# An own order of work for each engine, column halves of the weights, residual in place and two FFN buffers in a decoder kernel

### What is the reference?

```python
# self-attention: 16 heads of 64, a relative bias from 10 basis rows per head
Q, K, V = X @ Wq + bq, X @ Wk, X @ Wv          # (256 -> 1024), split into heads
R = X @ Wr + br                                # (256 -> 16 * 10)
extra = einsum('bhtn,ntp->bhtp', R, D_ntT)     # D[n,t,p] = b_nd[n, t-p], causal
W = softmax(Q K^T / 8 + bias + extra);  x = layernorm(x + (W V) @ Wproj + bproj)
# cross attention: 16 heads of 16, causal, keys and values from ctx
x = layernorm(x + softmax(causal(qh kh^T / 4)) vh @ Wo.T)
# mixture of 8 experts of width 128; gates = softmax of the top 2 router logits, 0 elsewhere
hmid = gelu(einsum('th,eih->tei', x, w_fc))
out = einsum('teh,te->th', einsum('tei,ehi->teh', hmid, w_proj), gates)
x = layernorm(x + out)
```

### Which lines change?

The one step table is replaced by five lists, one for each engine (PE, ACT, DVE, POOL) and one for the DMA queue (SP), in which S, T, W, M (mask), E (exp), I (1/sum), P (copy), N (scaling) and A (output copy) of a slot are items like all others; the loads are items too. Banks of ps_f go round in the order of the PE's list. wq, wk and wv are loaded and split by column halves (half 0 of all three, then half 1) instead of by row halves, and Q, K and V of group 0 wait for the half that they read. The buffers xn, y and ax are gone: x is loaded into x1 and both norms and the first sum work in place there; the second sum and the third norm are in place in x2 (x1 in the last group); the output of cross attention overwrites qx. The hidden layer of the FFN has two buffers hid of its own, and hg two pairs, used in turn, in place of parts of at, qkv and x2_t. Work and sizes of all other instructions are the same.

```diff
-STEPS = {
...
-    -2: ("C/2@0", "XS@1", "Q/1@0 C/3@0"),
-    -1: ("R/2@0", "V/0@0 R/3@0", "RS/2@0 Q/2@0"),
-    0: ("", "", "K/1@0 C/4@0 V/1@0"),
-    1: ("C/5@0 RS/3@0 R/0@1", "C/6@0 K/2@0", "RS/0@1 K/3@0 LDX@0"),
...
+ORDER = {
+    "PE":
+        "R@0 R/1@0 C@0 Q@0 C/1@0 K@0 K/1@0 R/2@0 C/2@0 S/0 R/3@0 C/3@0 Q/1@0 C/4@0 C/5@0 V@0 Q/2@0 S/2 T/0 K/2@0 "
+        "V/1@0 T/1 R@1 C/6@0 K/3@0 C/7@0 KX@0 S/4 W/0 Q/3@0 C@1 T/2 Q@1 C/1@1 K@1 T/3 R/1@1 V/2@0 R/2@1 S/6 T/4 "
...
+    "ACT":
+        "SPLIT@0 SPLIT/1@0 R@0 SPLIT/2@0 SPLIT/3@0 R/1@0 SPLIT/4@0 Q@0 SPLIT/5@0 K@0 K/1@0 SPLIT/6@0 R/2@0 Q/1@0 "
...
+    "DVE":
+        "XS@0 SPLIT@0 CONST@0 RS@0 SPLIT/1@0 XS@1 SPLIT/2@0 C@0 C/1@0 RS/1@0 C/2@0 RS/2@0 SPLIT/4@0 CS@0 C/3@0 "
+        "SPLIT/6@0 M/0 SPLIT/7@0 C/4@0 M/1 SPLIT/8@0 I/0 C/5@0 P/0 I/1 M/2 RS/3@0 SPLIT/9@0 P/1 C/6@0 SPLIT/10@0 "
...
+    "POOL":
+        "XS@0 SPLIT/3@0 XS@1 SPLIT/5@0 N/0 N/1 CS@0 N/2 N/3 N/4 N/5 N/6 N/7 XS@2 CONST@0 N/8 N/9 N/10 N/11 LDX@0 "
...
+    "SP":
+        "LW@0 LBR@0 XS@0 LCO@0 LBQ@0 LTO@0 LW/1@0 LW/2@0 XS@1 LW/3@0 PAD@0 LW/4@0 LW/5@0 LW/6@0 C@0 CS@0 LW/7@0 "
+        "LW/8@0 C/1@0 B@0 C/2@0 B/1@0 C/3@0 B/2@0 C/4@0 LW/9@0 LW/10@0 B/3@0 LWP@0 B/4@0 C/5@0 LW/11@0 LW/12@0 "
...
+def items_of(engine):
+    return [(w.split("@")[0].split("/")[0], int((w.split("@")[0] + "/0").split("/")[1]), int((w + "@0").split("@")[1]))
+            for w in ORDER[engine].split()]
+def banks_of():
+    return {it: j % 3 for j, it in enumerate(it for it in items_of("PE") if it[0] in BANKED)}
...
-        xn = sb("xn", 2 * E)
-        y = sb("y", 2 * E)
...
-        ax = sb("ax", KC * N2)
...
-        hg = [sb(f"hg{j}", 2 * N2, F32R) for j in range(3)]
-        hg_hi, hg_lo = [hg[0], hg[1], x2_t[0]], [hg[2], x2_t[1]]
+        hid = [sb(f"hid{j}", 2 * N2) for j in range(2)]
+        hg = [pair(f"hg{j}", 2 * N2) for j in range(2)]
...
+        def ring(it):
+            return 4 * it[2] + it[1]
         def hidden_of(it):
 
-            m = it[1] % 4
-            return both((at if it[2] < NG - 1 else qkv)[:, m * 512:(m + 1) * 512], it)
+            return both(hid[ring(it) % 2][:, :], it)
+        def low_of(it):
+            return both(hg[ring(it) % 2][1][:, :], it)
+        def high_of(it):
+            return both(hg[ring(it) % 2][0][:, :], it)
 
         def x3_of(g):
 
-            return xn if g < NG - 1 else y
+            return x2_of(g)
...
-        def chunks(src, halves_of, cols, factor):
-            return [(src[k * P:(k + 1) * P], [t[:, k * cols:(k + 1) * cols] for t in halves_of], factor) for k in range(KC)]
...
+        def half(src, halves_of, j, factor):
+            return [(src.rearrange("(k p) n -> p k n", p=P)[:, :, j * 512:(j + 1) * 512],
+                     [t[:, :].rearrange("p (k n) -> p k n", k=KC)[:, :, j * 512:(j + 1) * 512] for t in halves_of], factor)]
...
-        split_w += chunks(wq, wq_s, HD, -1.0 / 8.0) + chunks(wk, wk_s, HD, 1.0) + chunks(wv, wv_s, HD, 1.0)
+        for j in range(2):
+            split_w += half(wq, wq_s, j, -1.0 / 8.0) + half(wk, wk_s, j, 1.0) + half(wv, wv_s, j, 1.0)
...
+                elif what == "LDX":
+                    need(sp, pe["X1T"], g - 1)
+                    need(sp, ev["WO"], g - 1)
+                    if g == 1:
+                        wait_split(sp, NW)
+                    sp.dma_start(x1[g % 2][:, :].rearrange("p (s e) -> p s e", s=2), x_g[g]).then_inc(ld_xn, 16)
...
-            first_use = {"R": 1, "Q": 3, "K": 5, "V": 7, "RT": EARLY + 1, "QX": EARLY + 2, "KX": EARLY + 3, "VX": X_SPLIT,
+            first_use = {"R": 1, "RT": EARLY + 1, "QX": EARLY + 2, "KX": EARLY + 3, "VX": X_SPLIT,
...
+                if g == 0 and n % 2 == 0 and what in ("Q", "K", "V"):
+                    wait_split(te, "QKV".index(what) + 2 + 3 * (n // 2))
...
-                    h = (hg_hi[m % 3], hg_lo[m % 2])
+                    h = hg[ring(it) % 2]
...
-                    need(act, scores["B"], 8 * g)
+                    need(act, pe["WO"], g)
...
-                    if n == 0 and g < NG - 1:
-                        act.wait_ge(pe["WP"], sum(u[0] == "WP" for u in mob_users[:mob_users.index(("MO", 0, g))]))
-                        need(act, h_lo, 4 * g)
-                    elif n == 0:
-                        act.wait_ge(summed["A"], 4 * NG)
+                    if n >= 2:
+                        wait_low(act, n - 2, g)
+                    elif g:
+                        wait_low(act, n + 2, g - 1)
...
-                        need(act, h_lo, 4 * sum(u[0] == "MO" for u in mob_users[:mob_users.index(("WP", 0, g))]))
+                        if g == 0:
+                            wait_split(act, EARLY)
...
+            for it in items_of("ACT"):
+                if it[0] == "E":
+                    exps(it[1])
+                elif it[0] == "A":
+                    av(it[1])
...
-                    nc.vector.tensor_tensor(y[:, :], MOB[:, :], xn[:, :], ALU.add).then_inc(ev["WP"], 1)
+                    nc.vector.tensor_tensor(x1[g % 2][:, :], MOB[:, :], x1[g % 2][:, :], ALU.add).then_inc(ev["WP"], 1)
                 elif what == "WPT":
-                    norm_stats(y, it, 0, ev["WP"])
+                    norm_stats(x1[g % 2], it, 0, ev["WP"])
                 elif what == "LN1":
-                    need(dve, pe["X1T"], g - 1)
-                    need(dve, ev["WO"], g - 1)
-                    if g == 1:
-                        wait_split(dve, NW)
-                    norm_apply(x1[g % 2], y, it, 0)
+                    norm_apply(x1[g % 2], it, 0)
...
-                    m, h = n % 4, hidden_of(it)
-                    hi, lo = (both(t[:, :], it) for t in (hg_hi[m % 3], hg_lo[m % 2]))
                     dve.wait_ge(ev["GB"], 4 * g + n + 1)
-                    if m == 2 and g < NG - 1:
-                        dve.wait_ge(pe["FC"], 4 * g + 4)
-                    if g == NG - 1 and n < 3:
-                        dve.wait_ge(pe["MO"], 4 * g)
-                    elif g < NG - 1 or m == 3:
-                        need(dve, pe["MO"], 4 * g + n - 2)
-                    nc.vector.tensor_copy(hi, h).then_inc(h_hi, 1)
+                    need(dve, pe["MO"], ring(it) - 1)
+                    nc.vector.tensor_copy(high_of(it), hidden_of(it)).then_inc(h_hi, 1)
                     if low_on_dve(n, g):
-                        if m == 3:
-                            dve.wait_ge(pe["MO"], 4 * g + n - 1)
                         dve.wait_ge(h_hi, 4 * g + n + 1)
-                        nc.vector.tensor_tensor(lo, h, hi.bitcast(F32), ALU.subtract).then_inc(h_lo_dve, 1)
+                        nc.vector.tensor_tensor(low_of(it), hidden_of(it), high_of(it).bitcast(F32), ALU.subtract).then_inc(h_lo_dve, 1)
...
```

More of the change, by code:

```diff
@@ L139, in schedule @@
         halves += [("A", g), ("B", g - 1)]
[L140 to L148, removed]
+    return halves + [("B", groups - 1)]
 SPLITS = 7 + 12
@@ L175, in decoder_kernel @@
     assert T == P and E == 2 * P and DQ == 64 and XD == 16 and I == P and NE == 8 and R3 <= P
-    halves, FIRST, END, table = schedule(NG)
+    halves = slot_halves(NG)
     SLOTS = HALF * len(halves)
[L179 to L185, removed]
+    BANK = banks_of()
+    on_pe, on_dve = items_of("PE"), items_of("DVE")
+    mob_users = [it for it in on_pe if it[0] == "WP" and it[1] == 0 or it[0] == "MO" and it[1] == 0 and it[2] < NG - 1]
+    raw_users = [it for it in on_dve if it[0] in ("XS", "CS")]
     def before(users, it):
@@ L456, in load_raw @@
                 sp.dma_start(raw[:, :].rearrange("p (k n) -> p k n", k=KC), src).then_inc(done, 16)
[L458 to L476, removed]
+            def item(it):
+                what, n, g = it
+                if what == "LW":
+                    load_w(n)
+                elif what in ("XS", "CS"):
+                    load_raw(it)
+                elif what == "LBR":
+                    sp.dma_start(br_s[0:R3, :], br[:, :]).then_inc(ld_br, 16)
+                elif what == "LTO":
+                    sp.dma_start(c_s[0][0:R3, :], b_diag[:, :]).then_inc(ld_toep, 16)
+                elif what == "LCO":
+                    sp.dma_start(const[:, :], consts[:, :]).then_inc(ld_const, 16)
+                elif what == "LBQ":
+                    sp.dma_start(bq_s[:, :], bq[:, :]).then_inc(ld_bq, 16)
+                elif what == "PAD":
+                    sp.wait_ge(const_pool, 1)
+                    sp.dma_start(scratch[:, :].rearrange("k (t w) -> t k w", w=ROW)[:, :, 4 * T:ROW],
+                                 c_s[1][:, 0:T].unsqueeze(1).to_broadcast([P, 8, T])).then_inc(pad_w, 16)
+                elif what == "LWP":
+                    sp.dma_start(wp_s[:, :].rearrange("p (c n) -> p c n", n=E),
+                                 wproj.rearrange("(c p) n -> p c n", p=P)).then_inc(ld_wp, 16)
+                elif what == "LWO":
+                    sp.dma_start(wo_s[:, :].rearrange("p (c n) -> p c n", n=E),
```

(165 more changed lines are left out.)

18 lines of the change are left out of this document (5 added, 13 removed), and 131 rows, old and new, of tables (ORDER, STEPS).

### What does the profiler show before the change?

The page is one execution under the profiler, slowest core; times in us unless marked ns, Lnnn a source line. Parts: engine busy times, 40 slices in busy tenths (PEclk is TensorE's granted clock), DMA queues, the critical chain, the costliest instruction groups (busy, mean ns, idle before and its releaser), DMA issues.

```text
span 390.1 us, 8504 instructions; the slowest of 8 cores (374.3 to 390.1 us)
## 1 busy us (share of the span) xinstructions
PE 342.3 (88%) x2864; PEld 308.8 (79%) x2864; DVE 246.7 (63%) x981; ACT 209.4 (54%) x699; POOL 121.4 (31%) x129
## 2 busy tenths in 40 slices
PE   0089699799897889889999999999999979999995
PEld 0089588698796778879887899987889869889994
DVE  1675487736665496487767754667657677758442
ACT  2446367465574267555746874576559434835100
POOL 3233041222424132353321343352414532262102
PEclk9999989589999999999999999999999985999556
DMA  7947585633400023513002214130000000000000
GB/s 200 305 141 207 157 257 170 189 83 131 121 20 1 29 81 110 164 40 97 3 29 78 86 55 109 27 111 29 0 3 2 3 1 29 0 2 3 27 0 27
DMA packets 20055, 30.45 MB, mean 78 GB/s; under 512 B 2230, under 2 KB 9910, under 8 KB 20014
## 3 DMA queue, kind: packets, MB, share of 16 engines
q1 hardware_dynamic: 20014, 29.93, 25.6%
HBM read 19.96 MB, written 9.96 MB: 77 GB/s over the span
## 4 chain that ended last, share of the span: by engine, by line
PE 57%; DVE 13%; issue 9%; DMA 8%; POOL 7%; ACT 5%; SPq 1%; DVEq 0%; POOLq 0%; ACTq 0%
PE ps_f L542 8%; PE ps_f L543 7%; PE ps_f L544 7%; PE ps_mo L587 6%; PE ps_t L745 6%; POOL prob L1280 4%; ACT prob L869 4%; PE ps_s L730 4%; PE ps_mo L573 4%; PE ps_av L774 3%; DMA bias_scratch<-c_s 3%; PE ps_s L573 3%; PE ps_av L768 2%; DMA at<-in_wq 2%; PE ps_f L628 2%
## 5 line engine op out<-in xcount | busy, mean ns | idle before, releaser
L869 ACT ACTIVATE prob<-prob,low 128x128 f32<-128x128 f32 x256 | 99.6, 391 | 72.9 <-DVE low L1180 72.5
L1280 POOL TENSOR_TENSOR prob<-prob,inv 128x512 f32<-128x512 f32 x64 | 68.3, 1067 | 163.0 <-DVE inv L1189 162.9
L1200 DVE COPY prob_t<-ps_t 128x512 f32<-128x512 f32 x64 | 43.9, 686 | 42.0 <-PE ps_t L745 42.0
L745 PE MATMUL ps_t<-const,prob 128*128 128x128 f32 x256 | 42.9, 293 | 7.0 <-POOL prob L1280 6.8
L869 ACT ACTIVATION_READ_ACCUMULATOR prob<-prob,low 128x1 f32 x256 | 48.0, 188 | 0.0
L745 PEld LDWEIGHTS ps_t<-const,prob 128*128 128x128 f32 x256 | 29.5, 146 | 14.6 <-POOL prob L1280 10.2
L1180 DVE CUSTOM_DVE_ANT_0 prob<-ps_s,bias 128x128 f32<-128x128 f32 x128 | 29.5, 285 | 12.1 <-PE ps_s L730 7.0
L1180 DVE CUSTOM_DVE_ANT_0 prob<-ps_s,const 128x128 f32<-128x128 f32 x128 | 29.3, 284 | 6.2 <-PE ps_s L730 6.1
L628 PE MATMUL ps_f<-toep,r_st 120*128 120x256 f32 x64 | 16.1, 340 | 16.4 <-DVE r_st L987 13.1
L587 PE MATMUL ps_mo<-wp_s,at 128*128 128x256 f32 x128 | 29.1, 381 | 0.0
L999 DVE TENSOR_TENSOR c_s<-ps_f,const 128x512 f32<-128x512 f32 x32 | 21.8, 683 | 8.7 <-PE ps_f L628 6.4
(11 more groups left out here) (182 smaller groups left out, 954.6 us busy)
## 6 DMA issues: line engine op xcount, KB each, us to landing
bias_scratch<-c_s SPq DMA_DIRECT2D x32, 256.0 KB, 2.5
bias<-bias_scratch SPq DMA_DIRECT2D x32, 256.0 KB, 3.4
raw<-in_x_t SPq DMA_DIRECT2D x4, 256.0 KB, 4.3
at<-in_wv SPq DMA_DIRECT2D x2, 512.0 KB, 8.7
raw<-in_ctx_t SPq DMA_DIRECT2D x4, 256.0 KB, 2.8
wp_s<-in_wproj SPq DMA_DIRECT2D x1, 1024.0 KB, 10.8
xn<-in_x SPq DMA_DIRECT2D x4, 256.0 KB, 3.9
x<-in_wfc_t SPq DMA_DIRECT2D x4, 256.0 KB, 2.7
```

The costliest lines, as they stand in the source:

```text
L745: last = nc.tensor.transpose(TP[:, h * T:(h + 1) * T], prob[k % 2][:, h * T:(h + 1) * T], ident[:, :])
L869: nc.scalar.activation(p[:, h * T:(h + 1) * T], p[:, h * T:(h + 1) * T], ACT.Exp, bias=low[k % 2][:, h:h + 1], scale=-1.0, accum_out=total ...
L1200: nc.vector.tensor_copy(prob_t[k % 2][:, :], TP[:, :]).then_inc(prob_out[kind], 1)
L1280: nc.gpsimd.tensor_tensor(p, p, inv[k % 2][:, :].unsqueeze(2).to_broadcast([P, 4, T]), ALU.mult).then_inc(normed[kind], 1)
```

### How long did it take before?

| | before |
|---|---|
| time, median of 3 | 395.69 us |
| span of the profiled execution, slowest core (6) | 390.1 us |
| spans of the cores | 374.3 to 390.1 us |
| PE busy | 342.3 us, 88% |
| DVE / ACT / POOL busy | 63% / 54% / 31% |
| mean granted clock, core 6 (core 5, the fastest) | 0.931 (0.981) |
| chain that ended last | PE 57%, DVE 13%, issue 9%, DMA 8%, POOL 7%, ACT 5% |

### Did it help?

The kernel after takes 363.97 us (median of 4 runs, 359.24 to 370.08), the kernel before 394.27 us beside it (392.78 to 395.98). In two of the four runs of after, 370.08 and 365.37 us, one core ran at a lower mean clock and 7 to 9 us longer than the next (368.2 us at 0.956, 363.5 us at 0.965), and the ratio leaves these two out.

The account below looks back on a forecast made before the run. The prediction took the PE to bound the kernel, so only idle time and lower-clock time could be won. Gains of 2, 5 and 5.5 us, 12.5 us in sum, less about 1 us, gave 384 us, range 375 to 394.

Parts of the forecast that it names:

- That the PE's work bounds the kernel: Whole kernel: PE busy 88% of the span with unchanged work, so only 47.8 us idle and lower-clock time can be won.
- the 0.74 between 60 and 80 us: Granted clock after the gaps between 40 and 80 us: costs 5 us, of which about 2 us were counted as gain.
- The end: Last 10 us, with 4.8 us of PE idle time: the last layer norm stays, no gain counted.
- The start: First 20 us: r_st made earlier and second R projection moved into its wait; loads as large, gain 2 us.
- 40 to 80 us: Bias write beside weight loads: column halves let K and V start earlier; half of 6.6 us idle plus clock, 5 us.
- The middle: Waits for normalised probabilities and layer norms: own order per engine saves half of some 11 us, 5.5 us.
- The cost of the two hidden buffers and of the in-place residual: FFN: the ring of two hidden buffers ties each gelu to the low part two steps back, costing about 1 us.
- the way to slower: Two-deep ring and residual load into x1 stop PE once per group, four at 2.5 us, gains halved: 400 us; chance 0.10.

### Why was the prediction wrong, and what made the 30 us?

**The main cause.** The kernel fell from 394.27 to 363.97 us because the new order leaves the tensor engine (PE) almost without gaps between its first and last self-attention scores, starts them earlier, and keeps the clock full in the last FFN. A gap costs twice here: once its own length, and once the clock that it can bring down. About half of the gain is idle time and about half is clock: on the median core the PE's idle time fell from 48.9 to 34.0 us, and its busy time, for the same 2864 matmuls, from 336.7 to 322.2 us. The last FFN shows the clock best. In the profiled execution of the kernel before, six of eight cores do it at a granted clock of 0.50, 1.2 GHz, for 13 us or more, and need 51.3 to 56.9 us from the last score to the end; the two that keep 1.00 need 43.7. After, every core of the profiled execution keeps 1.00 and needs 43.6. When one item of the new list was moved so that the PE waited 1.05 and 0.60 us in that stretch, the clock fell on all eight cores, stayed down to the last matmul on seven, and the kernel took 373.0 us: 9.0 us for 1.65 us of waiting.

**That the PE's work bounds the kernel: right, but the clock was mis-sized.** The prediction said that the work of the PE is the same and so only its idle time can be won, "and time at the lower clock". It counted about 10 us of idle time in all and 2 us of clock, by the 0.74 between 60 and 80 us. On the slowest cores, which it was worked out from, idle time fell by 11.8 us (47.8 to 36.0) and busy time by 17.6 us (342.3 to 324.7). So the sum for idle time was about right, in part by luck, as the terms below were not; the clock was put at a ninth of what it gave.

**The end: this is the step that failed.** The prediction took from the last part of the kernel only that the last layer norm stays, and put the gain there at nothing. The page and the windows of before had shown a clock of 0.75 between 350 and 370 us and 0.50 between 370 and 380 us, on an engine that was busy nearly all the time. That was a loss of 10 us (20 x 0.25 + 10 x 0.50), and it was taken as given without a reason. From the last score to the end the median core went from 53.3 to 43.6 us, 9.7 us less, with the norm where it was. All of it is the clock, as the two cores that kept it before needed 43.7 us too.

**The start: forecast 2 us, measured 4.2 on the median core and none on the slowest.** The first score came at 30.1 us before and at 25.9 after, medians of the cores. On core 0 of after, the slowest, it came at 30.2. There the wait for the stacked R factors fell from 10.1 us (core 6 of before) to 2.0, as forecast, and a wait of 4.4 us for the ACT to empty the bank of a Q tile stands in its place; on the other cores that wait is 0.3 to 3.5 us. In the ACT's new list the split of the second half of wq stands ahead of that evacuation, and its load took 12.76 us to land. On the chain of core 0 it reads:

```profile
11.04 12.76 DMA vx<-in_wq
23.84 0.94 issue
24.78 0.83 ACT qkv L804 x2
25.65 0.58 PE ps_f L535
```

With the column halves alone in the old kernel the first score came at 31.2 us and the time was 394.01 us beside 392.16: no gain, so the start was gained by the order. The prediction also read 19.35 us of idle time in the first 20 us, where its rows give 18.4 (20 less 0.95 and 0.65); that changed no term of its sum.

**40 to 80 us: forecast 5 us, measured 9.4 on the slowest cores and some 7.7 on the median one.** On the slowest cores idle time of the PE there fell from 6.6 to 2.4 us, and what the clock took from 7.0 us (20 x 0.09 + 20 x 0.26) to 1.8 us (20 x 0.09). The forecast halved both.

**The middle: forecast 5.5 us, too small.** From the first to the last self-attention score, which holds the 40 to 80 us too, the median core gained 19.9 us: 12.1 us of idle time (18.8 to 6.7) and 7.0 us of busy time at a higher clock. The forecast named the waits behind the norms and the probabilities as small and counted half of them. On the slowest cores, in this stretch, the waits for the probabilities fell from 5.6 to 1.8 us, those of the bias matmuls for the DVE from 6.1 us to 0.2 and those for a norm from 2.3 to none. Why the table had them is seen at one norm of before (its chain, core 6):

```profile
129.84 3.47 PE ps_mo L587 x16
...
134.06 0.77 DVE stat L951 x2
...
135.68 0.71 POOL rstd L1236
136.39 1.15 POOL prob L1280
137.58 0.67 PE ps_t L745 x4
```

In one table for all engines an item stands at the same step for each. So DVE and GpSimd do sum, statistics and root before they go on with the slot whose transposes the PE needs next. With own lists, masks and copies of the slots stand between the parts of the norm. When seven norms were put back in one piece on those two engines, and nothing was changed on the PE and the ACT, the kernel took 378.7 us, 14.8 us more, again part wait and part clock. But only 7.6 us of that fell between the first and last self-attention scores; another 6.7 fell where the new order had gained nothing over the old. So a run ties 7.6 of the 19.9 us to the norms, and the rest is read from the traces. And when, in the old table, only the transpose behind one norm was moved out of its way, the PE waited 2.21 and 2.91 us at other places, and nothing was won.

**The cost of the two hidden buffers and of the in-place residual: forecast 1 us, and the way to slower through them.** In after, none of the eight cores shows a wait of the PE for the ACT's gelu, and the wait for a low part is 0.3 us, so two buffers cost next to nothing with the new order. They do with the old one: with the table's order of the last FFN put into the new kernel, the PE waited for the gelu five times on one core, 9.4 us in all, the gelu waited for a buffer, and the kernel took 387.1 us. So the way to slower was there, and the order of the list is what closes it. The in-place residual was not run by itself, since the order and the buffers lean on each other: the DVE's sum into x2 waits for the store of the group before, which in the old table stands later. That part is open.

**What stays open.** In the profiled execution of the kernel before, the tail lost its clock on six of eight cores with one wait of 0.37 us in it. Two attempts to hold the clock there, one product moved and the last steps rewritten, gave 393.8 us beside 392.2 and 401.7 beside 393.0, but both brought waits of their own; in the first, two cores kept the clock through waits of 1.02 and 0.33 us. With a transpose moved further up and the tail as it was, six cores kept it. That short waits can take the clock on every core is shown, in the kernel after; what decides it in the kernel before, the short wait, the run of 128-column matmuls or what came ahead, is not.

### What carries over to other kernels?

Multiply each core's span by its mean granted clock before forecasting: what is left over is, roughly, a loss that a better order may give back, and it shows nowhere as idle time. Check it against a core that kept its clock on the same work, such as the two that needed 43.7 us here for what took the others up to 56.9. Look for the stretches at 0.50 with a busy tensor engine and for the wait ahead of each; waits of 1.65 us in sum, ahead of work that does not bring the clock back, cost 9 us here. Compare medians over the cores as well as the slowest core, which in after hid a start that was 4 us shorter. Where several engines share one step table, split long chains such as a norm into parts and let each engine place its part on its own; moving the item on the waiting engine alone only moved the wait.

### What did the runs show of the hardware?

- A fully busy tensor engine can stay at the lower of its two clocks for a long time: in the kernel after with a gap added in the tail, core 0 shows 4.00 us busy in 4 and clock 0.50 from 344 to 364 us, about 20 matmuls in each window where 36 ran at 1.00. After a longer wait near 300 us (2.75 us on core 4) the clock was back within some 3 to 12 us, depending on the core.
- A short wait takes the clock in some cases and not in others: the same instruction stream of the kernel before kept 1.00 to the end on cores 0 and 5, and fell to 0.50 on the other six. With one product moved in it, two cores kept 1.00 through waits of 1.02 and 0.33 us. In the new order, waits of 1.05 and 0.60 us took it on all eight. What decides it is not shown.
